# Longer rings for the expert rows, the output bias work moved ahead of the expert loop, and all fills on one queue

## The chip, the cores and the metric

The kernel runs on one core of one Trainium2 chip. The metric is the time of one execution on the device in microseconds (us), taken as the median over several runs. Engines are named as in the profile: PE is TensorE (PEld its weight loads), DVE is VectorE, ACT is ScalarE, POOL is GpSimd, SP is SyncE. A "q" behind a name (SPq, ACTq) is the engine's instruction queue, in which the DMA issues stand.

## The reference

A small vision tower in float32: 64 images of 96x96 are cut into 36 patches each, embedded to 128 numbers, a class token is put in front (37 tokens an image, 2368 tokens in all), then one attention layer and one layer of hierarchical experts follow. The change touches only the expert layer:

```
c1 = sum_k onehot(top2(x @ g1)) * softmax            # 8 groups, 2 picked
c2 = sum_k onehot(top2(x @ g2[g])) * softmax         # 8 experts in each group, 2 picked
h  = relu(x @ W1[g,e] + b1[g,e])                     # 64 experts, hidden width 256
y  = h @ W2[g,e] + b2[g,e]
out = x_in + sum_g c1[g] * sum_e c2[g,e] * y[g,e]    # so 4 experts of 64 per token
```

Since the sum is linear, `out = (x_in + c @ b2) + sum over the 4 picks of weight * (h @ W2)`, where `c` is the 64-wide row of combined weights of a token. The kernel computes the bracket (called the base here) apart from the four picked rows.

## The kernel before, in words

**Stages.** Embedding and normalization, attention over 32 pairs of images, routing in three batches of token tiles, the loop over expert tiles, and the output stage. There are 19 tiles of up to 128 tokens (`TILES`, the last has 64 rows) and 106 expert tiles (`EXPERT_TILES`). Each expert tile has 128 rows, two halves of 64 that may belong to two experts.

**Dispatch.** While routing a batch, DVE works out for every token and pick the row in a DRAM table, `x_dram`, that has a fixed range for each of the 64 experts. POOL then sends each of the 19 x 4 sets of up to 128 normalized rows there with an indirect DMA (`dispatch`, L534 to L550, the DMA at L547). Each row carries its token-and-pick number and its weight. Since an expert's last half-tile may be only partly covered by real rows, each expert's range is followed by 64 filler rows whose number is out of bounds: `fill_rows` (L316 to L321) issues one DMA of 64 rows for each expert. It needs `counts_known` (the number of rows of each expert), and for each eight experts it first loads eight row numbers into registers (L311). SP fills for experts 0 to 31 (L396) and ACT for 32 to 63 (L686). The last 4 of 32 pieces of the expert weights (514 KB each, L380, called from L391 to L392) overwrite memory from which batch 1 is dispatched, so SP waits for the transfers of that batch (L390), loads them, and then does its fills.

**Expert loop.** From L399 SP waits for the tile tables, for all fills and for all dispatch transfers. For each expert tile it issues two gathers of 64 rows from `x_dram` into a ring slot `xg[:, slot]` (L414), after a load of eight register values on every fourth tile (L411, recorded at L311). There are `RING = 8` slots. From tile 8 on, SP first waits until the scatter of the tile that used the slot eight tiles earlier has landed (`y_scattered`, L409). PE turns the rows (L880), multiplies by W1 (L887, 16 small matmuls) and W2 (L899, 8). DVE copies the two halves' weights out of the resident table (L1148, two copies a tile), copies the turned rows (L1152) and makes one quarter of the relu (L1156). ACT makes the other three quarters (L697), and scales the result by the row's weight into `y_sb[:, slot]` (L707, which waits for the same scatter at L705). POOL scatters the 128 rows to their token-and-pick place in `y_dram` (L584).

**c and the base.** Before POOL's first scatter, and after the last dispatch transfer has landed, POOL computes `c_all`, the weights of all tiles, in nine tensor operations (L566 to L578). After the last scatter of the loop has landed, ACT and PE work through the 19 tiles in `biases`: ACT copies c (L721), PE turns it (L914), ACT copies that out (L726), PE multiplies by b2 (L918). DVE adds the token row (L1171) into `acc[:, i % 2]`.

**Output stage.** After the last scatter SP loads the four picked rows of each token tile, 256 KB, into `y_got` (L424), with `GOT = 4` slots. POOL adds them in two operations (L594 into `y_pair`, L597 into `y_sum`), DVE adds that to `acc` (L1174), and SP stores it (L431). DVE waits for the store before last (L1170) before it writes `acc` again.

All engines run their lists in order; semaphores join them. Nothing is planned at run time.

Of the kernel before, what the change touches and what calls it, by code (L numbers as in the profile page):

```python
# [50 lines left out]
RING = 8  # L51
# [8 lines left out]
GOT = 4  # L60
# [33 lines left out]
def build(nc, patches, small, w_dram, b2_dram, out):  # L94
# [3 lines left out]
    with ExitStack() as ctx:  # L98
# [112 lines left out]

        prod = at([P, LARGEST, NG, NE])
# [27 lines left out]
        c_part = at([P, TILES, 2, NE])  # L240
        c_prod = at([P, TILES, NG, NE])
# [5 lines left out]
        c_now = at([P, 2, 2, EXPERTS])  # L247
        cT = at([EXPERTS, 2, P])
        acc = at([P, 2, D])
# [66 lines left out]
        def fill_rows(eng, e0, e1):  # L316

            for e in range(e0, e1):
                if (e - e0) % AT_ONCE == 0:
                    first = numbers(eng, fill_base, e, AT_ONCE, FILL - HALF)  # L320
                eng.dma_start(x_dram[ds(first[(e - e0) % AT_ONCE], HALF)], fill[:, :]).then_inc(S["filled"], 16)  # L321

        def scatters_to(r):
            return -(-(EXPERT_TILES - r) // RING)
# [11 lines left out]
        def _(sp):  # L336
# [104 lines left out]
        def _(pool):  # L441
# [111 lines left out]
            for b in (len(batches) - 2, len(batches) - 1):  # L553
                pool.wait_ge(dispatched[b % 2], 16 * sent(b))

            pool.wait_ge(S["tiles_known"], 1)
            n_c = [0]

            def link(ins):
                n_c[0] += 1  # L560
                ins.then_inc(S["c_step"], 1)
                pool.wait_ge(S["c_step"], n_c[0])

            sh2 = [share[:, 1, b, :].rearrange("p (i a) -> p i a", a=2).unsqueeze(3) for b in range(2)]
            c_tmp = c_prod.rearrange("p i g e -> p (i g e)")[:, 0:TILES * 2 * NE].rearrange("p (i a e) -> p i a e", a=2, e=NE)
            g.tensor_tensor(c_part, oh2[0], sh2[0].to_broadcast([P, TILES, 2, NE]), ALU.mult)  # L566
            link(g.tensor_tensor(c_tmp, oh2[1], sh2[1].to_broadcast([P, TILES, 2, NE]), ALU.mult))
            link(g.tensor_tensor(c_part, c_part, c_tmp, ALU.add))
            for a in range(2):
                sh1 = share[:, 0, a, 0:TILES].unsqueeze(2)  # L570
                ins = g.tensor_tensor(c_part[:, :, a], c_part[:, :, a], sh1.to_broadcast([P, TILES, NE]), ALU.mult)
            link(ins)
            call = c_all.rearrange("p i (g e) -> p i g e", g=NG)
            for a, out_ in ((0, call), (1, c_prod)):
                ins = g.tensor_tensor(out_, oh1[a].unsqueeze(3).to_broadcast([P, TILES, NG, NE]),
                                      c_part[:, :, a].unsqueeze(2).to_broadcast([P, TILES, NG, NE]), ALU.mult)
            link(ins)
            g.tensor_tensor(call, call, c_prod, ALU.add).then_inc(S["c_ready"], 1)  # L578


# [8 lines left out]
            for i in range(TILES):  # L589
                pool.wait_ge(y_loaded[i % GOT], 16 * (i // GOT + 1))  # L590
                if i >= 2:
                    pool.wait_ge(S["acc_done"], i - 1)
                n = P if i < TILES - 1 else LAST
                g.tensor_tensor(y_pair[0:n, i % 2], y_got[0:n, i % GOT, 0:2], y_got[0:n, i % GOT, 2:4], ALU.add  # L594
                                ).then_inc(S["pair_added"], 1)
# [6 lines left out]
        def _(act):  # L602
# [82 lines left out]
            act.wait_ge(S["counts_known"], 1)  # L685
            fill_rows(act, EXPERTS // 2, EXPERTS)  # L686
# [24 lines left out]


            act.wait_ge(S["c_ready"], 1)
            for r in range(RING):
                act.wait_ge(y_scattered[r], 16 * scatters_to(r))

            def biases(i, r, known, n):
                if live(known, 0, n):
                    if past(known, 2):
                        act.wait_ge(S["c_turned"], i - 1)  # L720
                    s.activation(c_now[:, r], c_all[:, ds(i, 1)].to_broadcast([P, 2, EXPERTS]), ACT.Copy  # L721
                                 ).then_inc(S["c_copied"], 1)
                    act.wait_ge(S["c_turned"], i + 1)
                    if past(known, 2):
                        act.wait_ge(S["b2_mm"], i - 1)
                    s.activation(cT[:, r], bank[r][0:EXPERTS, 0:P], ACT.Copy).then_inc(S["cT_done"], 1)  # L726
            steps(act, TILES, 0, biases)
# [3 lines left out]
        def _(pe):  # L731
# [141 lines left out]

            pe.wait_ge(S["tiles_known"], 1)

# [30 lines left out]


            pe.wait_ge(S["b2_loaded"], 16)

            def biases(i, r, known, n):  # L910
                pe.wait_ge(S["c_copied"], i + 1)
                if past(known, 2):
                    pe.wait_ge(S["cT_done"], i - 1)
                t.transpose(bank[r][:, 0:P], c_now[:, r].rearrange("p a e -> p (a e)"), ident[:, :]).then_inc(S["c_turned"], 1)  # L914
                pe.wait_ge(S["cT_done"], i + 1)
                if past(known, 2):
                    pe.wait_ge(S["base_done"], i - 1)
                t.matmul(bank[2 + r][:, 0:D], cT[:, r], b2[:, :], start=True, stop=True).then_inc(S["b2_mm"], 1)  # L918
            steps(pe, TILES, 0, biases)
# [3 lines left out]
        def _(dve):  # L923
# [206 lines left out]


# [33 lines left out]
            for i in range(TILES):  # L1165
                r = i % 2
                n = P if i < TILES - 1 else LAST
# [40 lines left out]
```

## Time and profile before

| what | us |
|---|---|
| median of 3 runs (lowest 512.25, highest 516.53) | 514.57 |
| the profiled execution, its own time | 513.08 |
| span of the profiled execution, first to last instruction | 511.1 |
| PE busy / DVE busy / POOL busy / ACT busy | 333.5 / 302.8 / 286.3 / 208.6 |
| DMA traffic, mean over the span | 99 GB/s |

The span is what the trace shows from its first to its last instruction; the profiled execution's own time is 2.0 us longer. No engine is busy for more than 65% of the span. On the time axis everything ahead of the expert loop takes until 283.5 us (SP's first gather), the expert loop until 471.7 us (the last scatter has landed) and the output stage until the end.

### The profile page before, as it was taken

The page shows a single profiled execution, that of the slowest core. Times are in us where ns is not written, and L with a number is a line of the kernel's source. Part 1 is how long each engine was busy: PE and PEld are TensorE (multiplying, and loading weights), DVE is VectorE, ACT ScalarE, POOL GpSimd, SP SyncE. Part 2 cuts the span into 40 slices and gives each one's busy share as a digit, 9 for nine tenths or more (in the row PEclk, how much of TensorE's full clock was granted, in tenths as well). Part 3 has the DMA queues.
Part 4 walks back from the last instruction along what each step waited for, and adds up shares of the span by engine and source line. Part 5 has one row for each costly group of instructions (what it writes and reads, how often), then busy time and mean ns, then how long its engine had stood idle before and what let it go on. Part 6 is the DMA issues. An engine that isn't in the chain of part 4 may idle for free. (4 is left out here: it accounts for less than half of the span.)

```text
span 511.1 us, 12576 instructions
## 1 busy us (share of the span) xinstructions
PE 333.5 (65%) x4129; PEld 233.8 (46%) x4129; DVE 302.8 (59%) x898; ACT 208.6 (41%) x758; POOL 286.3 (56%) x333
## 2 busy tenths in 40 slices
PE   3999699999964151411100397878787887885772
PEld 2666367777732030210000275656665665664441
DVE  0343456666637969879100676777787777774431
ACT  1343455555533150510000155656565565654330
POOL 5076674444300077477777855556665666565772
PEclk9999999999975555555555579999999999999555
DMA  8800039777300011012792112322232323220771
GB/s 323 283 12 3 4 103 324 208 210 211 118 0 0 0 49 52 32 53 63 203 188 78 37 46 69 77 74 77 72 89 63 79 76 77 70 56 16 215 213 46
DMA packets 41482, 50.73 MB, mean 99 GB/s; under 512 B 10797, under 2 KB 31186, under 8 KB 41424
## 3 DMA queue, kind: packets, MB, share of 16 engines
q1 hardware_dynamic: 33040, 39.12, 26.7%
q0 software_dynamic: 5824, 9.80, 6.1%
q10 hardware_dynamic: 2560, 1.07, 1.2%
q8 instruction: 32, 0.52, 0.4%
q14 instruction: 26, 0.21, 0.2%
HBM read 36.67 MB, written 15.36 MB: 102 GB/s over the span
## 5 line engine op out<-in xcount | busy, mean ns | idle before, releaser
L584 POOL DMA_INDIRECT y_dram<-arena x106 | 106.0, 1000 | 70.6 <-ACT arena L707 44.5
L1148 DVE COPY arena<-w 128x514 f32 x212 | 93.5, 483 | 59.9 <-issue 38.4
L697 ACT ACTIVATE arena<-bank,arena 128x64 f32<-128x64 f32 x318 | 76.6, 311 | 127.8 <-PE bank L887 125.1
L880 PE MATMUL bank<-ident,arena 128*128 128x128 f32 x106 | 35.7, 337 | 71.0 <-DMA arena<-x_dram 70.2
L887 PE MATMUL bank<-arena 128*64 128x64 f32 x1696 | 74.7, 232 | 2.6 <-DVE arena L1152 2.5
L547 POOL DMA_INDIRECT x_dram<-arena x48 | 46.3, 965 | 42.7 <-DVE arena L1102 28.4
L887 PEld LDWEIGHTS bank<-arena 128*64 128x64 f32 x1696 | 59.9, 141 | 16.3 <-DVE arena L1152 3.6
L899 PE MATMUL bank<-arena 128*64 128x128 f32 x848 | 66.0, 277 | 0.4 <-ACT arena L697 0.4
L510 POOL TENSOR_TENSOR arena<-arena,wp 128x592 f32<-128x592 f32 x32 | 38.1, 1193 | 35.6 <-PE bank L806 35.5
L880 PEld LDWEIGHTS bank<-ident,arena 128*128 128x128 f32 x106 | 15.0, 141 | 93.2 <-issue 47.1
L899 PEld LDWEIGHTS bank<-arena 128*64 128x64 f32 x848 | 45.8, 140 | 0.6 <-ACT arena L697 0.6
L707 ACT ACTIVATE arena<-bank,arena 128x128 f32<-128x128 f32 x106 | 39.9, 376 | 1.0 <-PE bank L899 0.6
L1152 DVE COPY arena<-bank 128x128 f32<-128x128 f32 x106 | 29.8, 281 | 11.3 <-PE bank L880 10.4
L547 POOL DMA_INDIRECT x_dram<-w,arena x28 | 27.8, 992 | 13.6 <-issue 7.9
L1156 DVE TENSOR_SCALAR arena<-bank,arena 128x64 f32<-128x64 f32 x106 | 29.2, 276 | 9.8 <-PE bank L887 9.0
L939 DVE RECIPROCAL arena<-arena 128x296 f32<-128x296 f32 x8 | 16.0, 2003 | 30.2 <-ACT arena L619 30.2
L744 PE MATMUL bank<-w,wp 128*128 128x288 f32 (+1 forms) x96 | 27.2, 438 | 8.3 <-DVE hT L927 8.3
L860 PE MATMUL bank<-arena,ones_b 128*128 128x448 bf16 (+1 forms) x3 | 2.4, 784 | 39.9 <-DVE arena L1062 39.9
L959 DVE TENSOR_REDUCE arena<-bank 128x8 f32<-128x296 f32 x32 | 14.9, 466 | 22.5 <-PE bank L806 22.5
L744 PEld LDWEIGHTS bank<-w,wp 128*128 128x128 f32 x96 | 19.8, 208 | 14.3 <-DVE hT L927 8.3
L792 PE MATMUL bank<-arena 128*64 128x296 f32 x128 | 22.4, 428 | 2.3 <-DVE bank L951 1.6
L640 ACT ACTIVATE ctxT<-bank 128x74 f32<-128x74 f32 x32 | 7.5, 233 | 35.9 <-PE bank L810 35.9
(171 smaller groups left out, 602.3 us busy)
## 6 DMA issues: line engine op xcount, KB each, us to landing
w<-w_in SPq DMA_DIRECT2D x32, 514.0 KB, 4.4
w<-patches_in SPq DMA_DIRECT2D x8, 864.0 KB, 6.0
arena<-x_dram SPq DMA_DIRECT2D x212, 32.5 KB
arena<-y_dram SPq DMA_DIRECT2D x18, 256.0 KB, 3.2
y_dram<-arena POOLq DMA_INDIRECT x106
out<-arena SPq DMA_DIRECT2D x18, 64.0 KB, 2.1
x_dram<-fill SPq DMA_DIRECT2D x33, 32.5 KB, 5.3
x_dram<-fill ACTq DMA_DIRECT2D x32, 32.5 KB
```

The source lines that it names most:

```text
L510: g.tensor_tensor(km[:, r].rearrange("p a (h s) -> p a h s", h=HEADS), keys.unsqueeze(2).to_broadcast([P, 2, HEADS, TOK]), mix.to_broadcas ...
L547: g.indirect_dma_start(x_dram, bass.IndirectOffsetOnAxis(pos_i[0:n, i, k:k + 1], 0), rows4[b % 2][0:n, i - i0, k], None).then_inc(dispatch ...
L584: g.indirect_dma_start(y_dram, bass.IndirectOffsetOnAxis(xg[:, slot, D:D + 1].bitcast(I32), 0), y_sb[:, slot], None, bounds_check=PICKED - ...
L697: last = s.activation(hidT[:, k % 2, half, x * HALF:(x + 1) * HALF], bank[2 + k % 2][:, col:col + HALF], ACT.Relu, bias=w_now[:, k % 3, x, ...
L707: s.activation(y_sb[:, k % RING], bank[4 + k % 2][:, 0:D], ACT.Copy, scale=xg[:, k % RING, D + 1:D + 2]).then_inc(S["y_done"], 1)
L744: last = t.matmul(bank[0][:, 0:GP], wp[:, C_TOKW + c * P:C_TOKW + (c + 1) * P], x_sb[:, ds(i, 1), c].rearrange("p g n -> p (g n)"), start= ...
L880: t.transpose(bank[j % 2][:, 0:P], xg[:, j % RING, 0:D], ident[:, :]).then_inc(S["x_turned"], 1)
L887: last = t.matmul(out_[c * HALF:(c + 1) * HALF, col:col + HALF], w_now[:, k % 3, x, half * P + c * HALF:half * P + (c + 1) * HALF], xgT[:, ...
L899: last = t.matmul(bank[4 + k % 2][x * HALF:(x + 1) * HALF, 0:D], hidT[:, k % 2, half, x * HALF:(x + 1) * HALF], w_now[:, k % 3, x, W1_COLS ...
L1148: v.tensor_copy(w_now[:, j % 3, x], w[:, ds(e[x] * W_COLS, W_COLS)])
L1152: v.tensor_copy(xgT[:, j % 2], bank[j % 2][:, 0:P]).then_inc(S["x_ready"], 1)
L1156: v.tensor_scalar(hidT[:, k % 2, 1, HALF:P], bank[6 + k % 2][:, 0:HALF], w_now[:, k % 3, 1, HID + 1:HID + 2], 0.0, ALU.add, ALU.max).then_ ...
```

## The change

Five edits, all behind the routing:

1. `RING` goes from 8 to 12: rows gathered and rows to be scattered have 12 slots.
2. `c` is computed by DVE, directly after the tile tables, while POOL still issues the dispatch. It uses the routing's own memory (`oh2[0]` in place, `logits` as scratch).
3. `biases` (ACT and PE) stands ahead of the expert loop. DVE adds the result in place into `h_tok`, and PE waits for all 19 of these adds before its first expert tile.
4. The first of the two adds of picked rows moves from POOL to DVE, which adds the pairs of tile i and then the sum of tile i-1 into `h_tok`; SP stores from `h_tok`. `GOT` goes from 4 to 6. The waits for stores of `acc` are gone.
5. All 64 fills are issued by SP, ahead of its wait for batch 1 and of the last four weight loads.

```
-RING = 8
+RING = 12
-GOT = 4
+GOT = 6
@@ memory: c_now and cT over the routing's scratch, acc, c_part gone; c_tmp, c_prod over logits
@@ block.sync
+            sp.wait_ge(S["counts_known"], 1)
+            fill_rows(sp)
             sp.wait_ge(dispatched[1], 16 * sent(1))
             for p in range(late, PAIRS):
                 load_w(p)
-            sp.wait_ge(S["counts_known"], 1)
-            fill_rows(sp, 0, EXPERTS // 2)
...
                 sp.wait_ge(S["acc_done"], i + 1)
-                sp.dma_start(rows[i * P:i * P + n], acc[0:n, i % 2]).then_inc(out_stored[i % 2], 16)
+                sp.dma_start(rows[i * P:i * P + n], h_tok[0:n, i]).then_inc(out_stored[i % 2], 16)
@@ block.gpsimd
-            (waits for the dispatch, then the nine operations that make c_all)
             for i in range(TILES):
-                pool.wait_ge(y_loaded[i % GOT], 16 * (i // GOT + 1))
+                pool.wait_ge(S["pair_added"], i + 1)
                 if i >= 2:
                     pool.wait_ge(S["acc_done"], i - 1)
-                g.tensor_tensor(y_pair[...], y_got[..., 0:2], y_got[..., 2:4], ALU.add)
-                pool.wait_ge(S["pair_added"], i + 1)
                 g.tensor_tensor(y_sum[...], y_pair[..., 0], y_pair[..., 1], ALU.add)
@@ block.scalar
-            act.wait_ge(S["counts_known"], 1)
-            fill_rows(act, EXPERTS // 2, EXPERTS)
-            act.wait_ge(S["tiles_known"], 1)
-            (expert loop)
             act.wait_ge(S["c_ready"], 1)
-            for r in range(RING):
-                act.wait_ge(y_scattered[r], 16 * scatters_to(r))
             steps(act, TILES, 0, biases)
+            act.wait_ge(S["tiles_known"], 1)
+            (expert loop)
@@ block.tensor
+            pe.wait_ge(S["b2_loaded"], 16)
+            steps(pe, TILES, 0, biases)
             pe.wait_ge(S["tiles_known"], 1)
+            pe.wait_ge(S["base_done"], TILES)
             (expert loop)
-            pe.wait_ge(S["b2_loaded"], 16)
-            steps(pe, TILES, 0, biases)
@@ block.vector, after tiles_known
+            (the nine operations that make c_all, on oh2[0], c_tmp, c_prod)
+            for i in range(TILES):
+                dve.wait_ge(S["b2_mm"], i + 1)
+                v.tensor_tensor(h_tok[:, i], bank[2 + i % 2][:, 0:D], h_tok[:, i], ALU.add).then_inc(S["base_done"], 1)
             (waits for dispatch and weights, expert loop)
-            for i in range(TILES):
-                dve.wait_ge(S["b2_mm"], i + 1)
-                if i >= 2:
-                    dve.wait_ge(out_stored[r], 16 * (i // 2))
-                v.tensor_tensor(acc[:, r], bank[2 + r][:, 0:D], h_tok[:, i], ALU.add).then_inc(S["base_done"], 1)
-                dve.wait_ge(S["base_done"], i + 1)
-                dve.wait_ge(S["sum_added"], i + 1)
-                v.tensor_tensor(acc[0:n, r], acc[0:n, r], y_sum[0:n, r], ALU.add).then_inc(S["acc_done"], 1)
+            for i in range(TILES + 1):
+                if i < TILES:
+                    dve.wait_ge(y_loaded[i % GOT], 16 * (i // GOT + 1))
+                    if i >= 2:
+                        dve.wait_ge(S["sum_added"], i - 1)
+                    v.tensor_tensor(y_pair[...], y_got[..., 0:2], y_got[..., 2:4], ALU.add).then_inc(S["pair_added"], 1)
+                if i >= 1:
+                    k = i - 1
+                    dve.wait_ge(S["sum_added"], k + 1)
+                    v.tensor_tensor(h_tok[0:n, k], h_tok[0:n, k], y_sum[0:n, k % 2], ALU.add).then_inc(S["acc_done"], 1)
```

## Rows read from the trace of the kernel before

**Rows 1.** Waits: engine and line waited for, us in total, times, longest us.

```profile
PE bank L880 <- DMA arena<-x_dram: 70.2, 34, 39.9
SPq L414 <- DMA y_dram<-arena: 7.8, 10, 1.6
```

**Rows 2.** Chain of waits in order of time: start us, us, what.

```profile
347.41 4.01 DMA y_dram<-arena
...
352.88 0.47 SPq L414
353.53 0.47 SPq L414
...
354.74 0.47 SPq L414
...
469.53 2.12 DMA y_dram<-arena
```

**Rows 3.** Timeline, SP's gathers: start us, us, engine line operation, count, [idle, releaser].

```profile
283.52 6.76 SPq L414 DMA_DIRECT2D arena<-x_dram  x9
...
454.73 7.88 SPq L414 DMA_DIRECT2D arena<-x_dram  x10
```

**Rows 4.** Timeline, first expert tiles and one stretch without a gather wait.

```profile
294.73 1.02 POOL L584 DMA_INDIRECT y_dram<-arena  x1 [0.82 <-ACT arena L707]
...
297.11 1.12 PE L887 MATMUL bank<-arena 128*64 128x64 f32 x16
...
299.42 1.04 PE L887 MATMUL bank<-arena 128*64 128x64 f32 x16
...
302.40 0.69 PE L887 MATMUL bank<-arena 128*64 128x64 f32 x16
...
303.71 0.69 PE L887 MATMUL bank<-arena 128*64 128x64 f32 x16
```

**Rows 5.** Timeline, fills, last weight loads and dispatch.

```profile
237.58 24.07 ACTq L321 DMA_DIRECT2D x_dram<-fill  x32
...
247.90 2.25 SPq L380 DMA_DIRECT2D w<-w_in  x4
...
251.14 23.83 SPq L321 DMA_DIRECT2D x_dram<-fill  x32
...
283.94 1.58 DVE L1148 COPY arena<-w 128x514 f32 x2 [36.68 <-issue]
```

**Rows 6.** Line 380 from 246 to 252 us: time to landing.

```profile
DMA to landing us min/median/max: 5.0/6.8/8.7
```

**Rows 7.** Timeline: c on POOL, a DVE operation of like form.

```profile
238.18 0.62 DVE L1097 TENSOR_TENSOR arena<-bank,arena 128x448 f32<-128x448 f32 x1
...
288.40 1.12 PE L887 MATMUL bank<-arena 128*64 128x64 f32 x16
...
291.09 2.83 POOL L578 TENSOR_TENSOR arena<-arena 128x1216 f32<-128x1216 f32 x1
```

**Rows 8.** Timeline, output stage.

```profile
472.25 0.45 PE L914 MATMUL bank<-ident,arena 128*128 128x128 f32 x1 [4.48 <-ACT arena L721]
...
474.49 0.72 POOL L594 TENSOR_TENSOR arena<-arena 128x256 f32<-128x256 f32 x1 [3.98 <-DMA arena<-y_dram]
475.29 0.45 POOL L597 TENSOR_TENSOR arena<-arena 128x128 f32<-128x128 f32 x1
...
475.84 0.72 DVE L1174 TENSOR_TENSOR arena<-arena 128x128 f32<-128x128 f32 x1 [1.57 <-POOL arena L597]
...
482.15 0.33 DVE L1174 TENSOR_TENSOR arena<-arena 128x128 f32<-128x128 f32 x1
...
500.18 0.47 PE L914 MATMUL bank<-ident,arena 128*128 128x128 f32 x1
...
500.84 0.72 POOL L594 TENSOR_TENSOR arena<-arena 64x256 f32<-64x256 f32 x1
```

**Rows 9.** Busy time by stretch: us, engines, granted clock, DMA share, GB/s.

```profile
472.00:485.00 13.00, 9.87 (x25) 5.61 (x25) 4.90 (x13) 4.46 (x17) 8.62 (x15) 0.50 0.68 206
```

More of the change, by code:

```diff
@@ L209, in build @@
         xnT2 = at([P, 2, P])
+        free_after_routing = used[0]
         prod = at([P, LARGEST, NG, NE])
@@ L239, in build @@
         y_sb = at([P, RING, D])
-        c_part = at([P, TILES, 2, NE])
-        c_prod = at([P, TILES, NG, NE])
+        used[0] = free_after_routing
+        c_now = at([P, 2, 2, EXPERTS])
+        cT = at([EXPERTS, 2, P])
+        flat_logits = logits.rearrange("p i e -> p (i e)")
+        c_tmp = flat_logits[:, 0:TILES * 2 * NE].rearrange("p (i a e) -> p i a e", a=2, e=NE)
+        c_prod = flat_logits[:, 0:TILES * EXPERTS].rearrange("p (i g e) -> p i g e", g=NG, e=NE)
         used[0] = used_c
@@ L314, in numbers, with fill_rows @@
             return v
-        def fill_rows(eng, e0, e1):
-            for e in range(e0, e1):
-                if (e - e0) % AT_ONCE == 0:
+        def fill_rows(eng):
+            for e in range(EXPERTS):
+                if e % AT_ONCE == 0:
                     first = numbers(eng, fill_base, e, AT_ONCE, FILL - HALF)
-                eng.dma_start(x_dram[ds(first[(e - e0) % AT_ONCE], HALF)], fill[:, :]).then_inc(S["filled"], 16)
+                eng.dma_start(x_dram[ds(first[e % AT_ONCE], HALF)], fill[:, :]).then_inc(S["filled"], 16)
         def scatters_to(r):
@@ L550, in _ @@
                 dispatch(b)
[L553 to L578, printed above, removed]
             for j in range(EXPERT_TILES):
@@ L589, in _ @@
             for i in range(TILES):
-                pool.wait_ge(y_loaded[i % GOT], 16 * (i // GOT + 1))
+                n = P if i < TILES - 1 else LAST
+                pool.wait_ge(S["pair_added"], i + 1)
                 if i >= 2:
                     pool.wait_ge(S["acc_done"], i - 1)
-                n = P if i < TILES - 1 else LAST
-                g.tensor_tensor(y_pair[0:n, i % 2], y_got[0:n, i % GOT, 0:2], y_got[0:n, i % GOT, 2:4], ALU.add
-                                ).then_inc(S["pair_added"], 1)
-                pool.wait_ge(S["pair_added"], i + 1)
                 g.tensor_tensor(y_sum[0:n, i % 2], y_pair[0:n, i % 2, 0], y_pair[0:n, i % 2, 1], ALU.add
@@ L682, in _, with biases @@
                 s.activation(egap, gap, ACT.Exp).then_inc(S["exp_ready"], 1)
-            act.wait_ge(S["counts_known"], 1)
-            fill_rows(act, EXPERTS // 2, EXPERTS)
+            act.wait_ge(S["c_ready"], 1)
+            def biases(i, r, known, n):
+                if live(known, 0, n):
+                    if past(known, 2):
+                        act.wait_ge(S["c_turned"], i - 1)
+                    s.activation(c_now[:, r], c_all[:, ds(i, 1)].to_broadcast([P, 2, EXPERTS]), ACT.Copy
+                                 ).then_inc(S["c_copied"], 1)
+                    act.wait_ge(S["c_turned"], i + 1)
+                    if past(known, 2):
+                        act.wait_ge(S["b2_mm"], i - 1)
+                    s.activation(cT[:, r], bank[r][0:EXPERTS, 0:P], ACT.Copy).then_inc(S["cT_done"], 1)
+            steps(act, TILES, 0, biases)
             act.wait_ge(S["tiles_known"], 1)
@@ L710, in _ @@
                 expert(j)
-            act.wait_ge(S["c_ready"], 1)
-            for r in range(RING):
-                act.wait_ge(y_scattered[r], 16 * scatters_to(r))
[L717 to L727, printed above, removed]
         @block.tensor
@@ L871, in _, with biases @@
             last.then_inc(S["columns_mm"], 1)
+            pe.wait_ge(S["b2_loaded"], 16)
+            def biases(i, r, known, n):
+                pe.wait_ge(S["c_copied"], i + 1)
+                if past(known, 2):
+                    pe.wait_ge(S["cT_done"], i - 1)
+                t.transpose(bank[r][:, 0:P], c_now[:, r].rearrange("p a e -> p (a e)"), ident[:, :]).then_inc(S["c_turned"], 1)
+                pe.wait_ge(S["cT_done"], i + 1)
+                if past(known, 2):
+                    pe.wait_ge(S["base_done"], i - 1)
+                t.matmul(bank[2 + r][:, 0:D], cT[:, r], b2[:, :], start=True, stop=True).then_inc(S["b2_mm"], 1)
+            steps(pe, TILES, 0, biases)
             pe.wait_ge(S["tiles_known"], 1)
+            pe.wait_ge(S["base_done"], TILES)
             def expert(j):
@@ L905, in _ @@
                 expert(j)
-            pe.wait_ge(S["b2_loaded"], 16)
[L910 to L918, printed above, removed]
-            steps(pe, TILES, 0, biases)
         @block.vector
@@ L1129, in _ @@
             dve.wait_ge(S["tiles_known"], 1)
+            sh2 = [share[:, 1, b, :].rearrange("p (i a) -> p i a", a=2).unsqueeze(3) for b in range(2)]
+            v.tensor_tensor(c_tmp, oh2[1], sh2[1].to_broadcast([P, TILES, 2, NE]), ALU.mult)
+            link(v.tensor_tensor(oh2[0], oh2[0], sh2[0].to_broadcast([P, TILES, 2, NE]), ALU.mult))
+            link(v.tensor_tensor(oh2[0], oh2[0], c_tmp, ALU.add))
+            for a in range(2):
+                sh1 = share[:, 0, a, 0:TILES].unsqueeze(2)
+                last = v.tensor_tensor(oh2[0][:, :, a], oh2[0][:, :, a], sh1.to_broadcast([P, TILES, NE]), ALU.mult)
+            link(last)
+            call = c_all.rearrange("p i (g e) -> p i g e", g=NG)
+            for a, out_ in ((0, call), (1, c_prod)):
+                last = v.tensor_tensor(out_, oh1[a].unsqueeze(3).to_broadcast([P, TILES, NG, NE]),
+                                       oh2[0][:, :, a].unsqueeze(2).to_broadcast([P, TILES, NG, NE]), ALU.mult)
+            link(last)
+            v.tensor_tensor(call, call, c_prod, ALU.add).then_inc(S["c_ready"], 1)
+            for i in range(TILES):
+                dve.wait_ge(S["b2_mm"], i + 1)
+                v.tensor_tensor(h_tok[:, i], bank[2 + i % 2][:, 0:D], h_tok[:, i], ALU.add).then_inc(S["base_done"], 1)
             for b in (len(batches) - 2, len(batches) - 1):
```

9 lines of the change are left out of this document (4 added, 5 removed).

## The prediction

> **What bounds the kernel now.** I read the waits first, then the chain of waits, then the timeline of each queue. The waits show PE waiting for gathered rows for 70.2 us [rows 1], so in the expert loop PE is behind the gathers, and SP, which issues them, waits for scatters of `y_sb` [rows 1]. The chain shows the pattern: a scatter needs 4.01 us to land, and then SP issues gathers back to back, one every 0.65 us (352.88 to 353.53), with 1.21 us across each load of register values (353.53 to 354.74) [rows 2]. Four tiles are eight issues, seven gaps of 0.653 us and one of 1.21: 5.78 us, or 1.445 us a tile, when SP waits for nothing. Over the whole loop SP took from 283.52 to 462.61 us, 179.1 us for 106 tiles [rows 3], 1.690 a tile. The missing 0.245 us a tile is what SP waits for a free slot among eight. PE, when rows are there, takes a tile in 1.31 us (302.40 to 303.71) [rows 4]. So the order of limits is: eight slots at 1.69, SP's issue at 1.445, PE at 1.31.
>
> Ahead of the loop SP and ACT each issue 32 fills, in 23.83 and 24.07 us, 0.745 and 0.752 a fill [rows 5]. Behind the loop the pairs of picked rows follow each other from 474.49 to 500.84 us, 18 intervals of 1.464 us, while PE's steps of the base run from 472.25 to 500.18, 18 of 1.552 us [rows 8]. The two chains end within a us of each other, so the output stage is bound by the base.
>
> **Fills on SP alone.** They can start where ACT's did, at 237.58, as both wait for the same count. 64 at 0.745 take 47.7 us: until 285.3. Then the four weight loads and a register load: 3.24 us, from SP's 247.90 to 251.14 [rows 5]. SP's first gather is at 288.5 instead of 283.52 [rows 3]: **+5.0 us**. What hid this was ACT, working beside SP, and the dispatch, which ended before 283 and no longer covers it. From below: at the pitch of undisturbed gathers, (7 x 0.653 + 1.21) / 8 = 0.72, it is 46.1 us and +3.4. From above: the weight loads, once under the dispatch, now lie open. A load took 5.0 to 8.7 us to land [rows 6]; the last would be issued at about 287 and land between 292 and 296. DVE waits for it, and SP's gathers stand behind it in the same queue. In the middle PE's first W1 product comes at about 293.5 instead of 288.40 [rows 7]; at the upper end some 9 us later, which costs at most 3 us more than SP's own delay since SP runs ahead on twelve slots. I take +5.0, nearest to the rows of the fills themselves.
>
> The row says that a fill costs its queue 0.745 us, so two queues halve the time. In the Trainium skill, page "DMA: Bandwidth & Descriptors", section "Issuing engines are not separate DMA queues", starting DMAs on several engines only saves the sequencer's issue time, which is usually small relative to the transfer. By that rule the move costs nothing and the sum would be 5.0 us lower; that is a rival below.
>
> **Twelve slots.** Eight slots at 1.69 us a tile make a slot's turn 13.5 us, from its gather to the landing of its scatter, lateness of SP included. Twelve slots at SP's pace allow 12 x 1.445 = 17.3 us. So 3.8 us of room is left, and SP should hardly wait. The first tiles are the tight place: PE is at its half clock and takes 2.31 us a tile (297.11 to 299.42), and the first scatter is issued 6.3 us after the first W1 product (294.73 against 288.40) [rows 4, 7]. With the product at 293.5, five slow tiles and some 8.7 us from product to landing, slot 4 is free at about 311.4, and SP wants it for tile 16 at 288.5 + 16 x 1.445 = 311.6. No wait, but no margin; 0 to 3 us. For SP's pitch I take 1.475: its first nine gathers, which wait for nothing, took 6.76 us where 7 gaps, one long gap and the last issue make 6.25 [rows 3], and I carry about a third of that excess on. 106 x 1.475 = 156.4 against 179.1: **-22.7 us**. Ends: 1.445 (another -3.2) and 1.60 (+13.3), the second a rival. The way from the last gather to the landing of the last scatter, 469.53 + 2.12 = 471.65 [rows 2], stays as it is, since PE is at SP's heels at the end in both.
>
> **c on DVE, base before the loop: nothing.** DVE's nine operations have up to 1216 elements a partition. A like one of 448 took 0.62 us [rows 7], so three of 1216, three of 304 and three small ones make about 7 us, done by 254.5. DVE idles 36.68 us there [rows 5]. Then 19 steps at 1.552 us (29.5 us, PE at the same half clock [rows 9]) end at about 284. PE's wait for all base adds stands ahead of its first transpose, and so ahead of every product; the weights land at 292, so 8 us of cover is left. Without the fills and the weight loads the cover would be the dispatch, and about 1 us would show. ACT's 24 us of fills are gone from ahead of this work. POOL's dispatch issues may be slowed by DVE's adds beside them; SP is later than POOL by 5 us, which takes that. POOL loses its c operations, the last of which ran from 291.09 to 293.92 and held back the first scatter [rows 4, 7]; this helps only the first tiles, which do not set the end.
>
> **Output stage.** With the base gone, a tile needs: DVE's pair add, POOL's add of 0.45 us, and DVE's last add, 0.33 us [rows 8]. The pair add on DVE is not in the trace. From below 0.33 (half its width), from above POOL's own 0.72 [rows 8]; between 0.33 for 128 and 0.62 for 448 elements a line gives 0.45. The store of one tile waits no more for `acc`, and SP has two issues a tile, well under 1.2 us. The transfers carry 320 KB a tile: at a DMA share of 0.68 and 206 GB/s [rows 9] the full share would be 303 GB/s, 1.08 us a tile. If DVE's pair, POOL's add and DVE's last add overlapped freely, DVE would need 0.8. But DVE's adds next to POOL's took 0.72 instead of 0.33 (475.84 against 482.15) [rows 8]. So I take them as one after the other: 0.45 + 0.45 + 0.30 = 1.20 us a tile. 18 x (1.464 - 1.20) = 4.8, and the last pair add is 0.3 shorter: **-5.0 us**. Ends: 1.08 (-7.2) and 1.464 (0).
>
> In the Trainium skill, page "SBUF — State Buffer", section "SBUF: two separate sides", a DVE operation with two SBUF inputs and a GpSimd operation that reads SBUF lock each other out for a whole instruction. It speaks against moving half of the adds to DVE; by it the stage goes at 1.20, without it at 1.08, 2 us less. The row of 0.72 us agrees with it.
>
> **The sum.** +5.0 - 22.7 + 0 - 5.0 = -22.7 us. The profiled execution's span of 511.1 becomes 488.4 and its own time of 513.08 becomes 490.4. The median of the runs, 514.57, lies 1.5 us above that execution: **492 us**.
>
> **Rivals.**
> - **The loop's near-equal engines (0.12).** DVE, PE and POOL all need about 1.3 us a tile, and each wait costs something. If the pitch comes out at 1.60, halfway back and more, the loop gains 9.5 us and the time is 514.6 + 5.0 - 9.5 - 5.0 = 505. For it: the nine first gathers were slower than their sum. Against it: PE held 1.31 with all engines at work [rows 4].
> - **Fill issues cost nothing (0.05).** The start stays where it is: 492 - 5.0 = 487. Against it: 0.745 a fill on both queues [rows 5].
> - **The slots are not what binds (0.08).** The last scatter lands in 2.12 us, one amid others in 4.01 [rows 2]. If scatters drain at a fixed pace, four more in flight only stand longer: loop 0, start +5.0, output -5.0: 514.6, no change. Against it: DVE and PE go through several tiles at 1.31 between SP's waits.
> - **SP's queue becomes the bound before the loop, and the kernel slower (0.05).** If 64 fills on one ring push back on SP, each 0.1 us a fill costs 6.4 us. The gains are 27.7 us and the start moves by 64p - 42.7 us for a pitch p, so from p = 1.18 it is over 1% slower, and p = 1.3 gives 514.6 + 40.5 - 27.7 = 527. Against it: 0.745 on the trace, even beside weight loads.
> - **The change does not do what it says**, the base not hidden: steps of 2.0 us instead of 1.55 would end at 292.5, just at the cover's edge. It changes nothing, and is counted in the forecast.
>
> **How the numbers follow.** The forecast has 0.70. Its own ends are 485 (start +3.4, pitch 1.445, output 1.08, which are 1.6, 3.2 and 2.2 us below) and 500 (start +8, output unchanged). With the rivals at 487 and 505 the range of 8 in 10 is **483 to 506**; outside are the last two priced cases, 0.13. What can be told from no change in this kernel is about 1%, 5 us. Faster by more than that: 0.70 + 0.12 + 0.05 = 0.87. Within 1%: 0.08. Slower: 0.05.
>
> **What would show it.** SP's fills should last from 237.6 to about 285 and its first gather be at 288 to 289; ACT and PE should do the base between 254 and 284 with DVE's adds behind them. In the loop SP's gathers should go at 1.45 to 1.50 us a tile, with no wait for `y_dram` above 1 us after the first tiles, and PE's wait for gathered rows should be of many short pieces. The output stage should show pairs on DVE at about 1.2 us. The forecast is wrong if SP still waits for scatters in steady state, if the fills reach past 290, if PE stands at its wait for the base when the weights have landed, or if the pairs come no faster than 1.46 us.

## The result and the profile after

The changed kernel takes 496.03 us (median of 4 runs, 495.08 to 498.19) against 513.41 us on the same chip; the ratio is 0.967, with a 95% interval of 0.960 to 0.974. That is 17.4 us less in the medians and 14.7 us less in the spans of the profiled executions (511.1 to 496.4); the profiled execution of the changed kernel was the slowest of its four, 2.2 us above their median. I had forecast 22.7 us less and a time of 492, with a range of 483 to 506.

First the page of the changed kernel: its span, and the chain that ended last, by engine and by line.

```profile
span 496.4 us, 12549 instructions
...
SPq 37%; PE 28%; DVE 12%; issue 9%; DMA 4%; ACT 4%; POOL 3%; POOLq 0%; DVEq 0%; ACTq 0%
SPq L417 25%; SPq L324 7%; PE bank L712 5%; SPq L314 4%; DMA arena<-y_dram 3%; PE bank L760 3%; PE bank L812 3%; PE bank L768 3%; PE bank L782 3%; PE bank L796 3%; PE bank L790 3%; PE bank L774 1%; DVE arena L1010 1%; ACT arena L649 1%; DVE arena L1017 1%
```

The chain runs through SP's queue for 37% of the span: its gathers (L417), its fills (L324) and its register loads (L314). Of the landings of scatters, which stood all along the chain of the kernel before [rows 2], only the last is left in it. SP's own waits, in the second view, say the same: one line of them concerns `y_dram`, and it is the end of the loop (L421).

```profile
SPq L421 <- DMA y_dram<-arena: 10.2, 4, 5.3
```

The timeline of the changed kernel shows where the loop begins (columns as in [rows 3]).

```profile
237.62 46.44 SPq L324 DMA_DIRECT2D x_dram<-fill  x64
...
253.95 0.45 PE L848 MATMUL bank<-ident,arena 128*128 128x128 f32 x1 [7.56 <-ACT arena L663]
...
284.11 2.00 SPq L383 DMA_DIRECT2D w<-w_in  x4
287.00 12.33 SPq L417 DMA_DIRECT2D arena<-x_dram  x16
292.61 0.74 PE L863 MATMUL bank<-ident,arena 128*128 128x128 f32 x2 [9.11 <-DMA arena<-x_dram]
293.21 0.77 DVE L1134 COPY arena<-w 128x514 f32 x2 [9.38 <-issue]
```

The fills end at 284.1, the base has been made between 254 and 284, SP's first gather is at 287.00 (283.52 before [rows 3]), and PE starts at 292.6. Put together from the timelines of both kernels:

| part | before | after | measured | forecast |
|---|---|---|---|---|
| SP's first gather | 283.52 | 287.00 | +3.5 | +5.0 |
| SP's gathers, first to end of last | 179.1 | 167.9 | -11.2 | -22.7 |
| end of the gathers to first load of picked rows | 9.1 | 10.6 | +1.5 | 0 |
| that load to the last add | 31.0 | 22.3 | -8.6 | -5.0 |
| rest of the span | 8.4 | 8.6 | +0.2 | 0 |

With rounding the measured parts add to the 14.7 us of the spans. The loop gave half of what I had expected, the output stage more. These are single executions: in the six kernels of this document that have twelve slots and SP's gathers as they are (the changed kernel, fills on two queues, weights early, no base, pairs on POOL, four slots for picked rows) the gathers took 165.2 to 168.6 us, so the -11.2 could as well have come out between -10.5 and -13.9.

**Where the loop's gain stopped.** SP does not wait for a slot any more, and yet takes 1.584 us a tile, not 1.475. One line of the trace shows what is in between: the gather issues of the whole loop (durations of one in ns, least, median, largest).

```profile
L417 SPq DMA_DIRECT2D arena<-x_dram x212: 468/469/1757, 287.0 to 454.4; - x106
```

The median issue holds SP for 0.469 us, the longest for 1.757. Added up over the loop, the 212 issues take 13.4 us more than 212 x 0.468 us. In the kernel before the same excess was 10.3 us, and SP's idle gaps (those over 0.15 us) were 16.7 us. The changed kernel has 1.7 us of such gaps and no wait for a scatter, so some 15.0 us of the 16.7 were such waits. The profile puts 13.1 us of them down to scatters, 7.8 at the gathers [rows 1] and the rest at the register loads in front of them, in the kernel before:

```profile
SPq L311 <- DMA y_dram<-arena: 5.3, 4, 3.3
```

The longest issue of the changed kernel lies between 359 and 361 us. The view of line 417 in that stretch, and then the DMA queues there:

```profile
L417 SPq DMA_DIRECT2D arena<-x_dram x1: 1757/1757/1757, 359.1 to 359.1; - x1
```

```profile
q8 instruction: 1, 0.02, 4.4%
q14 instruction: 1, 0.01, 1.1%
```

There, one transfer of 16 KB of instructions passed on queue q8. In the loop of the changed kernel there are 20 of them, each on one DMA engine for 1.1 us in the mean, and 17 of SP's 212 issues are longer than 0.65 us: every one of these 17 overlaps a q8 transfer in time. They hold 12.4 of the 13.4 us.

### The profile page after: what moved, and what is told of

Same layout as the page of the kernel before. It is cut to its first block, busy times and chain, and to the rows that moved or that the text cites. A ratio compares the mean times of both kernels' runs of the same rounds, so it can differ in the third digit from the quotient of the medians.

```text
span 496.4 us, 12549 instructions
## 1 busy us (share of the span) xinstructions
PE 330.6 (67%) x4129; PEld 232.8 (47%) x4129; DVE 307.3 (62%) x925; ACT 208.0 (42%) x758; POOL 262.3 (53%) x306
## 4 chain that ended last, share of the span: by engine, by line
SPq 37%; PE 28%; DVE 12%; issue 9%; DMA 4%; ACT 4%; POOL 3%; POOLq 0%; DVEq 0%; ACTq 0%
SPq L417 25%; SPq L324 7%; PE bank L712 5%; SPq L314 4%; DMA arena<-y_dram 3%; PE bank L760 3%; PE bank L812 3%; PE bank L768 3%; PE bank L782 3%; PE bank L796 3%; PE bank L790 3%; PE bank L774 1%; DVE arena L1010 1%; ACT arena L649 1%; DVE arena L1017 1%
## 5 line engine op out<-in xcount | busy, mean ns | idle before, releaser
L1134 DVE COPY arena<-w 128x514 f32 x212 | 87.2, 454 | 30.0 <-PE bank L882 17.4
L870 PEld LDWEIGHTS bank<-arena 128*64 128x64 f32 x1696 | 59.2, 140 | 14.6 <-DVE arena L1138 2.1
L882 PEld LDWEIGHTS bank<-arena 128*64 128x64 f32 x848 | 45.4, 139 | 0.5 <-ACT arena L682 0.5
```

The source lines that it names most:

```text
L870: last = t.matmul(out_[c * HALF:(c + 1) * HALF, col:col + HALF], w_now[:, k % 3, x, half * P + c * HALF:half * P + (c + 1) * HALF], xgT[:, ...
L882: last = t.matmul(bank[4 + k % 2][x * HALF:(x + 1) * HALF, 0:D], hidT[:, k % 2, half, x * HALF:(x + 1) * HALF], w_now[:, k % 3, x, W1_COLS ...
L1134: v.tensor_copy(w_now[:, j % 3, x], w[:, ds(e[x] * W_COLS, W_COLS)])
```

## The experiments

All are edits of the changed kernel. The theory: **eight slots bound the loop before; with twelve, SP's issue binds it, and its issues are stretched by PE's instruction transfers.** The rivals: other engines set the pace and SP only follows; the weights' late landing sets the start; the output stage is paced by loads alone.

Ratios are to the kernel before on the same chip, with 95% intervals. Where two experiments are set side by side, I use the parts of their timelines as in the table above. Parts that an edit does not touch agree among the kernels to 1 to 3.4 us.

**Slots back to eight.**

```
-RING = 12
+RING = 8
```

> The changed kernel with RING back at 8, all else kept. Its trace shows the expert loop's gathers on SP from 287.00 to 454.87 us with no wait for a scatter; before the change 15 us of such waits stood in a loop of 179.1 us. Theory (slots bound the loop before, SP's issue binds it now): the waits come back, SP's gathers take 178 to 180 us again, time about 506 us (496 + 11.2, less 0 to 1.5). Rival (the loop got faster because c left POOL, the base left the end, or the gathers run less disturbed; the slots give nothing): the loop stays at 168 us, 496 us.

Measured 507.64 us, ratio 0.989 (0.985 to 0.993). SP's gathers take 177.3 us, idle gaps 15.5, excess of issues 10.0. SP's waits in this kernel (us in total, times, longest):

```profile
SPq L421 <- DMA y_dram<-arena: 10.4, 4, 5.2
SPq L314 <- DMA y_dram<-arena: 8.9, 7, 3.6
SPq L417 <- DMA y_dram<-arena: 4.0, 8, 0.8
```

The two lower rows are back. The slots are worth 9.4 us in the loop and 11.6 us in the time. Of the 13.8 us of waits that the longer ring takes away the loop keeps 9.4; the excess was 3.4 us larger with twelve slots, no more than single executions differ by. The rival that the slots give nothing, and that c on POOL or the base made the loop slow, falls: with c on DVE and the base ahead of the loop, eight slots are within 1.8 us of the loop before (179.1).

**Sixteen fills on ACT.**

```
-            fill_rows(sp)
+            fill_rows(sp, 0, 48)
@@ block.scalar, ahead of its wait for c
+            act.wait_ge(S["counts_known"], 1)
+            fill_rows(act, 48, EXPERTS)
```

> The changed kernel, but ACT issues the fills of experts 48 to 63 while it waits for c, and SP the other 48. Theory (SP's issue sets the end, so only SP's first gather counts): SP is done with fills and weights before the dispatch has landed, its first gather comes at 283.5 instead of 287.0, 3.5 us less: 492.5 us. Rival (the landing of the last weights and PE's first tile set the end): PE's first transpose goes from 292.6 to about 286.4, 6 us less: 490 us. Rival (fills on SP cost nothing): 496 us.

Measured 492.52 us, ratio 0.960 (0.956 to 0.965). The timeline of SP and ACT in this kernel:

```profile
237.11 11.43 ACTq L324 DMA_DIRECT2D x_dram<-fill  x16
237.18 34.70 SPq L324 DMA_DIRECT2D x_dram<-fill  x48
271.93 2.25 SPq L383 DMA_DIRECT2D w<-w_in  x4
```

```profile
283.50 4.50 SPq L417 DMA_DIRECT2D arena<-x_dram  x7
```

The first gather moves by exactly the 3.5 us that fills on SP alone had cost, and the time follows. The span fell by 6.5 us, of which 2.7 came from the loop itself, where the excess happened to be 10.7 instead of 13.4 us. PE starts 6.2 us earlier (286.39), and a fall of the span by 6.5 fits that as well as it fits 3.5 + 2.7, so this run alone does not part the two. The next, where PE starts earlier and SP later, does so better.

**The last weights before the fills.**

```
+            fill_rows(sp, 0, 16)
             sp.wait_ge(dispatched[1], 16 * sent(1))
             for p in range(late, PAIRS):
                 load_w(p)
-            (fill_rows(sp) ahead of the wait)
+            fill_rows(sp, 16, EXPERTS)
```

> The changed kernel, but SP issues 16 fills, then the last four weight loads, then 48 fills. The weights land under the dispatch; SP's first gather stays at 287.0 us. Theory (SP's issue sets the end): PE starts near 289.5 instead of 292.6 us, but the end stays: 496 us, within 1. Rival (weights landing late is what costs): 3 us less: 493 us.

Measured 498.76 us, ratio 0.972 (0.968 to 0.976); span 496.8.

```profile
248.79 2.01 SPq L383 DMA_DIRECT2D w<-w_in  x4
```

```profile
289.15 5.16 SPq L418 DMA_DIRECT2D arena<-x_dram  x8
291.99 0.44 PE L864 MATMUL bank<-ident,arena 128*128 128x128 f32 x1 [8.29 <-DMA arena<-x_dram]
```

The weights have landed 30 us before they are needed, and nothing is gained. SP's first gather came 2.1 us later than I expected, as the fills took longer next to the weights, and PE started 0.6 us earlier only, so the test is weaker than it was meant. By the ratios (0.972 against 0.967) the time is some 2.6 us longer, as SP's later gather would have it and not as PE's earlier start would; in the spans of the two profiled executions it is 0.4 us. So no cost of the late weights shows, but one of 1 or 2 us is not excluded.

**Each W1 product whole.**

```
-                        for c in range(2):
-                            last = t.matmul(out_[c * HALF:(c + 1) * HALF, col:col + HALF],
-                                            w_now[:, k % 3, x, half * P + c * HALF:half * P + (c + 1) * HALF], ...)
+                        last = t.matmul(out_[:, col:col + HALF], w_now[:, k % 3, x, half * P:(half + 1) * P], ...)
```

> The changed kernel, but each W1 product is one matmul of 128 output columns instead of two of 64: four issued products a tile instead of eight (L870). PE's instruction count falls by 8 matmuls and 8 weight loads a tile in the trace. In the changed kernel's trace 21 of SP's 212 gather issues are stretched, by 13 us in all, about every 8 us, each beside a 16 KB transfer of the instruction queue q8, of which there are some 20 in the loop, one per five tiles. Theory (these are PE's instructions being fetched, and the transfer holds SP's issue up): the q8 transfers of the loop fall to about 13 or 14 and the stretched issues to 8 or 9 us, time 4 to 5 us less, about 492 us. Rival (stretched issues have to do with the gathers and scatters themselves): 20 stretched issues stay, 496 us. Rival (PE's time is the bound after all): the tile gets up to 0.2 us shorter, 480 us.

Measured 655.83 us, ratio 1.277 (1.272 to 1.282). Half of my expectation came: in the loop the queues of this kernel show

```profile
q8 instruction: 13, 0.21, 0.3%
```

13 transfers instead of 20, for PE's smaller number of instructions. But PE became the bound by far, which no theory had. Its timeline in the loop, and the page's row of its granted clock in 40 slices:

```profile
401.51 1.89 PEld L869 LDWEIGHTS bank<-arena 128*128 128x128 f32 x8
401.69 0.37 ACT L692 ACTIVATE arena<-bank,arena 128x128 f32<-128x128 f32 x1 [0.40 <-PE bank L880]
...
401.78 1.81 PE L869 MATMUL bank<-arena 128*128 128x64 f32 x8
```

```profile
PEclk9999999995555555555555555555555555555555
```

The clock stays at its lower level of 1.2 GHz through the whole loop, though PE is busy in nine tenths and more of every slice; eight recorded products take 1.81 us. Sixteen half-wide ones took 1.12 us at the same clock [rows 7]. SP idles 153 us of this loop's 303. All 13 transfers overlap one or two of SP's issues, and yet SP's excess is only 2.4 us, with three issues over 0.65 us:

```profile
L417 SPq DMA_DIRECT2D arena<-x_dram x212: 468/468/982, 287.3 to 589.6; - x106
```

So a transfer alone does not hold an issue up for long; where SP's issues stand apart, most go through in 0.47 us.

**Most products left out.**

```
-                    for x, half in ((0, 0), (0, 1), (1, 0), (1, 1)):
+                    for x, half in ((1, 1),):
-                        for c in range(2):
+                        for c in range(1):
-                    for half in range(2):
-                        for x in range(2):
+                    for half in range(1):
+                        for x in range(1):
```

> The changed kernel with 10 of PE's 12 products of a tile left out (one W1 quarter and one W2 quarter are kept, so the output is not the reference's). PE has about a quarter of its instructions in the loop, all DMAs, DVE copies, scatters stay. Theory (PE's instruction transfers of 16 KB stretch SP's gather issues): the transfers of q8 in the loop fall from 20 to 3 to 6, the stretching from 13.4 us to 2 to 5, SP's gathers go in 155 to 159 us instead of 167.9, time 484 to 488 us. Rival (gathers and scatters hold each other up): stretching stays at 10 to 13 us, 494 to 496 us. Rival (another engine sets the pace): SP waits for scatters again.

Measured 487.08 us, ratio 0.951 (0.947 to 0.956). The queues in this kernel's loop, then in the changed kernel's:

```profile
q8 instruction: 4, 0.07, 0.2%
```

```profile
q8 instruction: 20, 0.33, 0.8%
```

The transfers go from 20 to 4, SP's excess from 13.4 to 2.6 us, and its gathers take 157.0 us: the pace is 1.481 us a tile, which is what I had forecast for the changed kernel. All gathers, scatters and weight copies are still there, so these by themselves do not stretch the issues. Without the excess SP's gathers take 154.4 us here (157.0 - 2.6) and 154.3 to 154.5 us in each of the six kernels named above: the excess is the whole of the difference between them. The row of this stretch shows one more difference: PE's clock is at its lower level.

```profile
300.00:445.00 145.00, 127.96 (x499) 68.20 (x499) 124.53 (x400) 97.73 (x397) 101.12 (x100) 0.50 0.31 80
```

So DVE (124.5 of 145 us busy) and POOL can go at 1.48 us a tile; neither holds the loop at 1.58. The q8 transfers go with the count of PE's instructions (20, 13 and 4). That such a transfer holds SP up while SP issues back to back is the reading that fits all the runs: in the changed kernel all 17 long issues lie beside one, here the excess goes with the transfers, and in the run of whole products, where SP mostly idles, it is small though 13 are left. It is argued and not shown alone, for this edit also takes work from PE; by which path a transfer would act, the runs do not show.

**Row numbers sixteen at a time.**

```
-                if j % (AT_ONCE // 2) == 0:
-                    n = min(AT_ONCE, (EXPERT_TILES - j) * 2)
+                if j % AT_ONCE == 0:
+                    n = min(2 * AT_ONCE, (EXPERT_TILES - j) * 2)
```

> The changed kernel, but SP loads the row numbers of eight tiles at once (16 registers) instead of four. In its trace the step across a register load is 1.21 us where others are 0.65, so each load costs SP 0.56 us; half of 27 loads go. Theory (the loop goes at SP's issue): 13 x 0.56 = 7.3 us less if a load of 16 takes as long as one of 8, 3 us less if it takes twice as long; 489 to 493 us. Rival (PE, DVE and POOL at 1.31 us and their waits on each other set the pace near 1.58, SP only follows): 496 us, and SP begins to wait for scatters.

Measured 495.68 us, ratio 0.967 (0.962 to 0.971). Register loads on SP in the loop, this kernel and then the changed one (ns, least, median, largest):

```profile
L314 SPq TENSOR_LOAD <-arena x14: 300/974/1106, 286.4 to 449.8; - x14
```

```profile
L314 SPq TENSOR_LOAD <-arena x26: 296/525/637, 292.2 to 452.0; - x26
```

A load of sixteen takes 0.97 us where one of eight takes 0.53, so two loads of eight become one that is barely shorter, and some 2 us are saved, not 7: SP's gathers take 165.2 us, 2.7 less, of which 0.7 is less excess. SP still waits for no scatter. In the time the saving is lost in the spread.

**Without the base.** ACT's, PE's and DVE's 19 steps are taken out, with PE's wait for them.

```
-            act.wait_ge(S["c_ready"], 1)
-            steps(act, TILES, 0, biases)
-            steps(pe, TILES, 0, biases)
-            pe.wait_ge(S["base_done"], TILES)
-            (DVE's 19 adds)
```

> The changed kernel with the 19 steps of the base left out on ACT, PE and DVE (c is still made; the output lacks c b2). Theory (the base is wholly hidden before the loop): first gather 287.0, all else unchanged, 496 us within 1. Rival (the base work takes something from what runs beside it, the dispatch or the fills): some us less, at most the 3.5 between dispatch and first gather.

Measured 495.53 us, ratio 0.966 (0.962 to 0.970), the first gather at 287.14. To within a us the base is hidden whole.

**Pair adds back on POOL.**

```
@@ block.gpsimd, for each tile
+                pool.wait_ge(y_loaded[i % GOT], 16 * (i // GOT + 1))
+                g.tensor_tensor(y_pair[...], y_got[..., 0:2], y_got[..., 2:4], ALU.add).then_inc(S["pair_added"], 1)
@@ block.vector
-                    (the same add and its waits)
```

> The changed kernel with the pair adds back on POOL (as before the change), GOT still 6 and the base still ahead of the loop. In the changed kernel the pairs go at 1.00 us a tile and the output stage took 8.6 us less than before. Theory (the base was the bound before, then POOL's two adds of 0.72 and 0.45 us would be): a pitch of 1.25 to 1.3, 18 x 0.28 = 5 us more than the changed kernel, 501 us. Rival (loads of picked rows set the pace, the engine of the add is nothing): 496 us.

Measured 500.43 us, ratio 0.977 (0.973 to 0.981). The pairs run from 465.63 to 487.43 us, 1.211 us a tile, where the changed kernel has 1.00. The timeline of this kernel:

```profile
472.49 0.45 POOL L572 TENSOR_TENSOR arena<-arena 128x128 f32<-128x128 f32 x1
...
472.90 0.72 POOL L569 TENSOR_TENSOR arena<-arena 128x256 f32<-128x256 f32 x1
```

POOL works almost without a gap, 0.45 + 0.72, and that is the pace. The base's leaving the stage and the six slots for picked rows together gave 18 x (1.464 - 1.211) = 4.6 us, the pair add's move to DVE 18 x (1.211 - 1.00) = 3.8 us more.

**Four slots for picked rows.**

```
-GOT = 6
+GOT = 4
```

> The changed kernel with GOT back at 4. A slot's turn in its output stage is load issue to landing 3 us and more, pair 0.43, sum 0.45, last add 0.28, store issue 0.34, load issue 0.43: some 5.5 us. Theory (the slots of picked rows matter too): 5.5 / 4 = 1.37 us a tile instead of 1.00, 18 x 0.37 = 6.7 us more: 502 us. Rival (SP's two issues and the transfer's pace of about 1 us set it): 496 us.

Measured 505.74 us, ratio 0.983 (0.977 to 0.988). The pairs go at 24.72 / 18 = 1.374 us a tile, as worked out, 18 x 0.374 = 6.7 us more. The time is longer by more than the 6 us expected, by some 8 us in the ratios (0.983 against 0.967). The timeline of this kernel shows DVE wait for a load:

```profile
479.94 0.43 DVE L1157 TENSOR_TENSOR arena<-arena 128x256 f32<-128x256 f32 x1 [1.53 <-DMA arena<-y_dram]
```

So the two moves of the output stage need the longer ring: with four slots the pitch goes from 1.464 to 1.374 only. The six slots with the base left in the stage were not run, so what they would give alone is open.

**One gather of eight on ACT.** With 16 fills on ACT as above; ACT issues the second gather of every fourth tile, six tiles ahead.

```
-                for x in range(2):
+                for x in range(1 if j % 4 == 3 else 2):
@@ block.scalar
+            def gather(jj):
+                if jj % 4 == 3 and jj < EXPERT_TILES:
+                    (wait for y_scattered of the slot, as SP does)
+                    row = numbers(act, tile_base, jj * 2 + 1, 1, FILL)[0]
+                    act.dma_start(xg[HALF:P, slot], x_dram[ds(row, HALF)]).then_inc(x_got[slot], 16)
+            gather(3)
             def expert(j):
+                if j > 0:
+                    gather(j + 6)
```

> The changed kernel with 16 of the 64 fills on ACT, and with one gather of eight (the second half of every fourth tile) issued by ACT six tiles ahead. Theory (SP's issue is the loop's bound, at 1.445 us a tile plus the stretching): SP has 0.65 x 26 = 17 us less to issue, ACT goes from 1.10 to about 1.34 us a tile; the loop's pace becomes 1.42 to 1.50 us, 8 to 15 us less than the 492.5 of fills on two queues: 478 to 485 us. Rival (PE, DVE, POOL and their waits set the pace near 1.57): 492 us. Rival (ACT's late relus hold PE up): above 495 us.

Measured 480.65 us, ratio 0.932 (0.928 to 0.937): 34.4 us below the kernel before, and below the changed kernel. SP's gathers take 152.1 us, 1.435 us a tile. The issues on SP and on ACT in this kernel:

```profile
L417 SPq DMA_DIRECT2D arena<-x_dram x186: 371/469/1657, 283.8 to 435.4; - x186
```

```profile
L686 ACTq DMA_DIRECT2D arena<-x_dram x26: 476/488/550, 283.6 to 428.4; - x26
```

SP's excess is still there, 14.7 us, and the 26 issues taken off it gave 13 us of loop against the fills on two queues (165.2). No other engine was at its limit at 1.58. This is the plainest evidence that SP's issue was the bound.

**Both small edits together**, 16 fills on ACT and loads of sixteen.

> The changed kernel with 16 of the 64 fills on ACT and row numbers loaded sixteen at a time. The two were measured alone: 3.5 us earlier first gather, and a load of 16 that takes 1.09 us (two of 8 took 1.04), which leaves 0.04 us and one step between instructions a pair of loads. Theory: the parts add, 492 us within 1.5. Rival (the load's length matters more than seen): 489 us.

Measured 493.39 us, ratio 0.955 (0.951 to 0.960), excess 14.0 us in this execution. The load of sixteen adds nothing that can be measured.

## Why the forecast was right, and where it missed

- **Direction and range: right.** The time lies 4 us above the forecast and inside the range. That it came so near is in part luck. In the spans the forecast was 8 us off: the loop and its tail gave 13 us less than forecast, and the start (1.5 us) and the output stage (3.6 us) gave 5 us more, for reasons of their own. Another 2.7 us lies between the spans and the medians.
- **Fills on SP alone: right in kind, at the lower end.** +3.5 us instead of +5.0. I took the pitch of 0.745 us from fills that ran beside weight loads; alone they go at 46.44 / 64 = 0.726. In the Trainium skill, page "DMA: Bandwidth & Descriptors", section "Issuing engines are not separate DMA queues", a second issuing engine saves only the issue time, which it calls usually small beside the DMA itself. The issue time is what counts here: the run with 16 fills on ACT gave back exactly 3.5 us, so the rival that the move is free falls.
- **Late weights: right as far as the runs can tell.** They land 5 us after the first gather, and loading them early gained nothing.
- **Twelve slots: the step that failed.** The mechanism was right, the term was mis-sized: -11.2 us for the gathers instead of -22.7. I took the whole difference between 1.690 and 1.445 us a tile, 25.9 us, for waits for a slot. In the trace of before, 15 us of it were that; 10.3 us were stretched issues, which twelve slots do not touch. The sum of SP's waits for scatters in the profile (7.8 us at the gathers [rows 1], 5.3 at the register loads) was half of 25.9 us, and that gap was there to be read. My allowance of 0.03 us a tile (3 us) stood for what measured 14.7 us (167.9 less 106 x 1.445), 13.4 of it stretched issues. I had taken it from the first nine gathers of the kernel before, where no issue is longer than 0.544 us, so it came from no stretched issue at all. The tail behind the last gather grew by 1.5 us besides: PE's last turn began 2.9 us after SP's last issue had ended, 1.6 before.
- **The room in the slots: right.** SP had no wait for a scatter in the loop.
- **The loop rival** gave 1.60 us a tile and 505 us. Its pace nearly came (1.584), but for another reason: with PE's instructions few or one gather of eight elsewhere, the same DVE and POOL went at 1.48 and 1.435, and at 1.435 PE had all its products.
- **c and the base cost nothing: right.** For the base the run without it shows it. For c, SP's first gather in the run with 16 fills on ACT is at 283.50 us, as before the change (283.52 [rows 3]), so c on DVE held up nothing ahead of it.
- **Output stage: right in kind, too small.** -8.6 us instead of -5.0, a pitch of 1.00 instead of 1.20, below my lower end of 1.08. The sum had no term for the six slots of picked rows, and with four of them both moves give 1.374 only. Besides, I had put three adds one behind the other. The timeline of the changed kernel shows what they do:

```profile
472.47 0.45 POOL L569 TENSOR_TENSOR arena<-arena 128x128 f32<-128x128 f32 x1 [0.36 <-DVE arena L1157]
472.52 0.69 DVE L1157 TENSOR_TENSOR arena<-arena 128x256 f32<-128x256 f32 x1
...
473.13 0.28 DVE L1163 TENSOR_TENSOR arena<-arena 128x128 f32<-128x128 f32 x1
473.28 0.45 POOL L569 TENSOR_TENSOR arena<-arena 128x128 f32<-128x128 f32 x1 [0.36 <-DVE arena L1157]
473.33 0.69 DVE L1157 TENSOR_TENSOR arena<-arena 128x256 f32<-128x256 f32 x1
```

DVE's pair add takes 0.69 us where it begins beside POOL's add and 0.43 where it begins alone, so it is held up for some 0.26 us of POOL's 0.45. In the Trainium skill, page "SBUF — State Buffer", section "SBUF: two separate sides", the one of the two that starts second is blocked for the whole instruction of the other; the trace agrees that one holds the other up, but not for the whole. The cycle of all three is 0.81 us, not 1.16. Beyond that DVE waits for picked rows. In this stretch

```profile
468.00:488.00 20.00, 0.00 (x0) 0.00 (x0) 13.17 (x38) 0.00 (x0) 8.59 (x19) 0.50 0.88 275
```

the DMA engines are busy for 0.88 and move 275 GB/s (0.68 and 206 before [rows 9]). SP's queue is full there too: from 476.2 to 481.0 us it issues one load and one store a tile with no gap above 0.06 us, and three loads in turn follow each other at 0.99 us.

```profile
478.55 0.43 SPq L427 DMA_DIRECT2D arena<-y_dram  x1
...
479.02 0.47 SPq L434 DMA_DIRECT2D out<-arena  x1
...
479.54 0.43 SPq L427 DMA_DIRECT2D arena<-y_dram  x1
```

Whether the transfers or SP's two issues set the 1.00 us, no run parts; I had called the issues well under 1.2 us and left them out. My 1.08 from a scaled share was above what came, so it was no lower end.

## What to carry to other kernels

When a queue is slower than its issues should make it, split the difference into idle gaps and long instructions before giving it all to one wait: the gaps go when the wait goes, the long instructions stay. Once a ring is long enough, the next limit can be the queue that issues into it: here SP had no wait for a slot left at twelve, and one gather of eight on an engine with room gave 13 us. Compare the total that the profile's waits give with the total that you mean to win.

## What was not expected of the hardware

- A DMA issue on SP that takes 0.47 us took up to 1.76 us beside a 16 KB instruction transfer. Kernels with 20 such transfers in the loop had 10.0 to 14.7 us of excess, the one with 4 had 2.6 us, and the one with 13, whose SP idles half of the time, 2.4 us. The 26 gather issues on ACT took at most 0.55 us; they are too few to say that ACT's queue is spared.
- Fp32 products with weights of 128 columns and 64 moving rows took 1.81 us for eight recorded ones at the lower clock, and PE's clock did not rise in 300 us of such work; sixteen with 64 columns took 1.12 us at the same clock, and there the clock did rise. Why the clock stayed down is open.
- A register load of sixteen numbers took 0.97 us and one of eight 0.53 us.
